# A message-passing transformer block on one core: the counter that frees the gather ring and the one-hot tiles is changed

### What does this kernel compute?

```python
xn = _layernorm(x)                                  # x: 6250 x 512
h = relu(xn @ W1 + b1)                              # 6250 x 256, the hidden rows
h = h @ W2 + b2
agg = segment_sum(h[dst], src, num_segments=6250)   # 100,000 edges
x = x + (h + agg) + mix(xn)                         # mix: linear attention and an MLP
x = x + ffn(_layernorm(x))                          # a wavelet step with a small MLP
```

### Which lines change?

GpSimd waits for a free ring place, and ScalarE for a free one-hot tile, on `g_add` instead of `g_mm`. The numbers waited for stay the same: the place or the tile was free when TensorE's last product that reads it had ended, and is now free when VectorE has added that product. All else is the same.

```diff
@@ GpSimd, gathers(end): before the two gathers into a ring place @@
                     if r >= RING:
-                        pool.wait_ge(g_mm, last_pair(r - RING) + 2)
+                        pool.wait_ge(g_add, last_pair(r - RING) + 2)
@@ ScalarE, one_hots(q): before the one-hots of batch q @@
                 if q > 1:
-                    act.wait_ge(g_mm, BP * (q - 1) + 1)
+                    act.wait_ge(g_add, BP * (q - 1) + 1)
```

### What did one profiled run look like?

How to read it: one execution, slowest core, us unless ns; L and a number is a source line. 1 busy time by engine, 2 the same in 40 slices (tenths; PEclk the granted TensorE clock), 3 DMA queues, 4 the chain that set the end, 5 groups by cost and what they waited for, 6 DMA issues and landing times.

```text
span 1766.7 us, 26852 instructions
## 1 busy us (share of the span) xinstructions
PE 1564.8 (89%) x8883; PEld 1266.4 (72%) x8883; DVE 1138.0 (64%) x2523; ACT 821.5 (47%) x1896; POOL 1000.0 (57%) x1057
## 2 busy tenths in 40 slices
PE   4999999898888999998999987898999887789896
PEld 3778877787667778777788766777777776466664
DVE  5899999997345566545555553655555544478786
ACT  2234445454364434434534564655554554355452
POOL 3023443344777667775777777767676766456610
PEclk9999999999999899999999988999899988799998
DMA  6024222222345555555555575555555654566542
GB/s 193 13 68 128 86 93 88 88 88 82 115 128 163 173 153 172 179 170 156 167 178 182 147 218 182 178 172 184 168 185 172 183 173 146 153 205 206 195 166 76
DMA packets 88683, 263.65 MB, mean 149 GB/s; under 512 B 18555, under 2 KB 20603, under 8 KB 88546
## 3 DMA queue, kind: packets, MB, share of 16 engines
q1 hardware_dynamic: 47490, 149.05, 24.8%
q0 software_dynamic: 41056, 112.88, 22.9%
HBM read 210.64 MB, written 44.90 MB: 145 GB/s over the span
## 4 chain that ended last, share of the span: by engine, by line
PE 38%; DMA 25%; DVE 18%; ACT 8%; issue 6%; POOL 4%; SPq 1%; DVEq 0%; POOLq 0%; ACTq 0%
DMA sb_step<-y_rows 9%; DVE sb_weights L1546 6%; DMA z_rows<-sb_step 6%; DMA sb_step<-sb_acc 4%; DMA sb_step<-x_t 4%; PE bank L1007 4%; PE bank L973 3%; PE bank L975 3%; PE bank L974 3%; ACT sb_weights L1357 2%; PE bank L1075 2%; PE bank L1076 2%; PE bank L1077 2%; DVE sb_step L1727 2%; PE turn_bank L935 1%
## 5 line engine op out<-in xcount | busy, mean ns | idle before, releaser
L671 POOL DMA_INDIRECT sb_weights<-hidden_rows,sb_weights x830 | 827.7, 997 | 386.7 <-issue 220.0
L1357 ACT ACTIVATE sb_weights<-sb_const,sb_weights 128x125 f16<-128x125 f16 x880 | 266.5, 389 | 65.8 <-PE turn_bank L937 65.8
L1853 DVE TENSOR_TENSOR sb_acc<-sb_acc,turn_bank 125x257 f32 x220 | 92.4, 420 | 143.3 <-PE turn_bank L937 134.9
L1853 DVE TENSOR_TENSOR sb_acc<-sb_acc,bank 125x257 f32 x220 | 92.3, 420 | 125.1 <-PE bank L937 112.5
L1546 DVE TENSOR_TENSOR sb_weights<-sb_weights 128x512 f32<-128x512 f32 (+3 forms) x256 | 164.4, 684 | 3.6
L1275 ACT ACTIVATE sb_step<-sb_step 125x256 f32<-125x256 f32 x100 | 48.9, 504 | 210.9 <-DVE sb_step L1719 210.2
L638 POOL TENSOR_SCALAR sb_const<-sb_const 125x2 f32<-125x2 f32 x25 | 9.6, 383 | 238.9 <-ACT sb_step L1259 238.9
L776 PE MATMUL bank<-sb_w_parts,sb_x_high 128*125 128x512 f32 (+1 forms) x400 | 139.2, 348 | 0.0
L778 PE MATMUL bank<-sb_w_parts,sb_x_low 128*125 128x512 f32 (+1 forms) x400 | 135.2, 338 | 0.0
L777 PE MATMUL bank<-sb_w_parts,sb_x_high 128*125 128x512 f32 (+1 forms) x400 | 135.0, 338 | 0.0
L1361 ACT ACTIVATE sb_weights<-sb_weights,sb_const 128x1000 f16<-128x1000 f16 x110 | 124.2, 1129 | 3.6
(11 more groups left out here) (364 smaller groups left out, 4330.3 us busy)
## 6 DMA issues: line engine op xcount, KB each, us to landing
sb_step<-x SPq DMA_DIRECT2D x63, 500.0 KB
sb_step<-x_t SPq DMA_DIRECT2D x50, 500.0 KB, 6.6
sb_weights<-hidden_rows,sb_weights POOLq DMA_INDIRECT x830, 4.5
y_rows<-sb_step SPq DMA_DIRECT2D x25, 500.0 KB
sb_step<-y_rows SPq DMA_DIRECT2D x25, 500.0 KB
z_rows<-sb_step SPq DMA_DIRECT2D x25, 500.0 KB
sb_step<-z_rows SPq DMA_DIRECT2D x13, 504.0 KB
out<-sb_step SPq DMA_DIRECT2D x13, 500.0 KB
```

The source lines that it names most:

```text
L671: pool.indirect_dma_start(out=ring[:, r % RING * 2 + h, 0:HID], out_offset=None, in_=table, in_offset=bass.IndirectOffsetOnAxis(ap=row_of[ ...
L1357: mm = act.activation(hit[q % 2][:, i, :], iota_h[:, :], ACT.Abs, bias=less_lane[:, q * BP + i // 2, i % 2:i % 2 + 1])
L1853: dve.tensor_tensor(dst, dst, (BE, BH)[n % 2][0:P, 0:RW], ALU.add).then_inc(g_add, 1)
```

### What were the times without the change?

| | |
|---|---|
| time, median of 3 | 1770.65 us (1767.32 to 1774.35) |
| the profiled execution's own time | 1768.66 us |
| its span in the profile | 1766.7 us |
| TensorE matmuls busy | 1564.8 us, 89% of the span |
| VectorE busy | 1138.0 us, 64% |
| GpSimd busy | 1000.0 us, 57% |
| ScalarE busy | 821.5 us, 47% |
| the chain that ended last | PE 38%, DMA 25%, DVE 18%, ACT 8%, issue 6%, POOL 4% |
| mean granted TensorE clock | 0.953 of full speed |

### Faster or slower?

The edit cost 0.74% of the run time.

The changed kernel takes 1782.91 us, median of 13 executions (1774.9 to 1795.61), against 1770.65 us before (13 executions, 1765.39 to 1776.38). The ratio is 1.0074, 95% interval 1.0052 to 1.0097: slower by 12 us, 0.74%. The forecast's range (1767 to 1784 us) holds it; its likeliest case, no change beyond 0.5%, does not.

The account below looks back on a forecast made before the run. The prediction took TensorE, busy 89% of the span, as the bound. Nothing for the later ring refill and about 3 us (0.2%) for later one-hots gave 1773 us expected, between 1767 and 1784 us.

Parts of the forecast that it names:

- likeliest case: Whole kernel: time stays within 0.5% of the kernel before, expected at 1773 us; chance 0.72.
- the path over the ring: GpSimd's wait for a free ring place before gathers, met 110 times: a refill 0.45 us later was to cost nothing.
- Both waits end 0.45 us later: GpSimd's ring wait and ScalarE's one-hot wait: each ends one addition later, some 0.45 us, read from a tail group.
- A later refill of the ring costs nothing, as it is twelve groups ahead: GpSimd's gathers: places are twelve groups ahead and TensorE hardly waits for rows, so 0.45 us later costs nothing.
- TensorE bounds the stages where the change acts: Stages with edge work: TensorE, busy 89% of the span, is the bound, and edge work is filler between its products.
- ScalarE's later one-hots cost about 3 us, and 19 us at worst: One-hot tiles: half of TensorE's 14 waits lengthen by 0.45 us, about 3 us; at worst 25 waits of 0.75 us, 19 us.
- ScalarE's later idling takes the delay up: ScalarE: most of 11 us of later one-hots is absorbed by its next idling, as before the transposed q copy, 209.9 us.
- The sum: Whole kernel: 7 times 0.45, about 3 us or 0.2%, all from one-hots, nothing from the ring.
- The rival named for a slower kernel: VectorE busy elsewhere, additions lagging 1 us and more, passed on by ScalarE: 19 us, 1790 us; slower by over 0.5%, chance 0.21.

### Why the forecast held the time but not its likeliest case

**The main cause.** The kernel became 12.3 us (0.74%) slower for the most part because ring places in the MLP stage come free later. With GpSimd's ring wait alone changed the kernel took 1779.15 us (ratio 1.0050, 1.0031 to 1.0069); with it changed in the MLP stage only, 1778.65 us (1.0054, 1.0036 to 1.0073).

That stage is bound by a loop through DMA transfers: the store of the z rows, then the x and y loads behind it, then ScalarE's norm rows, and so to the next store but one. The store leg is counted from the z store's issue to the x load's, the load leg from the y load's issue to the norm rows. GpSimd's pause moved out of the stretch in which the loads run (2.15 us of pauses in a load leg before, 1.52 us after) into the store leg (0.16 and 2.09 us), so that 1039 instead of 902 KB of gathered rows move beside the loads. The load leg grew from 12.06 to 12.60 us. The store leg grew from 10.33 to 10.73 us with fewer gathered bytes in it (1021 instead of 1108 KB), as the load under way at its issue ended later; the rest of it did not grow (5.21 and 5.05 us). The step went from 17.59 to 18.02 us, the stage from 436.5 to 444.9 us. The granted clock over the stage was not lower (0.92 of full speed before, 0.93 after).

That the range of 1767 to 1784 us holds the measured time is luck as far as the mechanism goes: the path over the ring stood in the forecast at nothing. The profiled execution of the changed kernel was 7 us slower than that of before, so about 5 us of the medians' difference lie in executions that left no records.

**Both waits end 0.45 us later.** This is the step that failed first. The number was read from one group of the tail, where VectorE stood waiting for the product. From the end of a group's product to the end of its addition the kernel before already has 1.5 us on average over all 440 groups, and 3.7 and 3.8 us for two of the six groups of an MLP step. In the changed kernel the mean of the MLP stage is 2.2 us, and it is 4.1 and 4.2 us for these two, since VectorE's program has a wait for gelus ahead of these additions. Two engines that meet at a semaphore in the mean do not meet within 0.45 us at each group. With these two additions moved ahead of the gelus the lags fell to 0.6 and 0.8 us and the changed kernel took 1778.3 us (ratio 1.0035, 1.0017 to 1.0054), about half of the loss back; the same move in the kernel before changed nothing (1773.0 us, ratio 1.0010, 0.9993 to 1.0027).

**A later refill of the ring costs nothing, as it is twelve groups ahead.** Half right. TensorE indeed never waited for gathered rows in the MLP stage, before or after: the full ring does hide the lateness from its consumer. What was left out is that the gathers are also traffic. The same chain of waits that gave PE 38% gave DMA 25%, with the y load at the head of the list, and in the MLP stage the y load and the z store are 32.6% and 22.9% of it; the forecast said "TensorE bounds the stages where the change acts" from its 89% busy share and never asked what bounds the MLP stage. Shown is that the cost is in this stage, that it goes with the ring wait and that the DMA legs, and only they, grew. That gathered bytes lengthen these legs is shown too: with gathers that move half of each row, in the same number and with the same waits, the store leg fell from 10.33 to 8.49 us and the load leg from 12.06 to 11.41 us, legs in which TensorE, whose clock rose too, has no part. That the changed place of the gathers within the step does it is argued from the records, not shown by a run, as none moved the gathers by other means. The load leg goes with the gathered bytes beside it: 12.06 to 12.08 us with 892 to 902 KB where the ring waits go by products, 12.60 to 12.68 us with 1039 to 1056 KB where they go by additions, 12.22 us with 899 KB with the two additions moved; and from step to step of the kernel before the correlation is 0.96. Half-size gathers did not settle it: waits by additions there left the MLP stage as it was (402.8 and 402.3 us), but GpSimd had hardly a pause left in that stage to move, and the kernel as a whole still lost 10.7 us. The Trainium skill, Trainium Kernel Development and Optimization, section Key Constraints, says that transfers issued from the queues of SyncE, ScalarE and GpSimd all run on the same 16 DMA engines and interleave; the shorter legs with half-size gathers agree with it.

**ScalarE's later one-hots cost about 3 us, and 19 us at worst.** Too high both ways. ScalarE's idling before one-hots did grow (65.8 to 87.2 us), but with the one-hot wait alone changed the kernel took 1773.76 us, ratio 1.0005 (0.9985 to 1.0025). The wait for one-hots on TensorE's weight loads was 21.6 us before and 23.0 us after; that of its matmuls, which the forecast left out, 13.6 and 14.6 us. That ScalarE's later idling takes the delay up was the part of the forecast that held: in the changed kernel it waited 201.4 us ahead of the copy of the transposed q, where it had waited 209.9 us.

**The sum.** It had the right sign and the wrong place: 3 us over the one-hots, nothing over the ring; measured are 12.3 us, of which the ring wait alone gives 7 to 9. The rival named for a slower kernel (ending at 1790 us; VectorE busy with other work when a product ends, the addition lagging by over 1 us) had the cause of the lag right and passed it on through the wrong engine.

**What stays open.** Why the change as a whole measured 0.74% where the ring part has 0.50% and the one-hot part 0.05%: the intervals allow the sum, and no run was made for a joint effect. Of the changed kernel with the two additions moved, 5.3 us over the kernel before with the same move are unexplained, as its MLP step was nearly as short (17.72 and 17.66 us). And with half-size gathers the waits by additions still cost 10.7 us (1720.62 instead of 1709.9 us), none of it in the MLP stage: 4.4 us in the tail, where VectorE waited 10.4 us instead of 1.2 us for roots that GpSimd computes behind its gathers, and 3.9 us in the second pass, for which no row was found and which is no more than that stage varied with whole rows (490.6 to 495.0 us); the rest lies outside these stages. With whole rows the same wait for roots grew from 2.7 to 15.6 us, and the tail kept its length (219.4 and 219.8 us).

### What carries over to other kernels?

When a wait is moved to a later counter, measure the lag between the two counters at every place in the program, not where both engines happen to wait for each other: the lag holds whatever the later engine's program puts ahead of its count. And a helper whose consumer never waits for it can still cost time through what it shares: ask which transfers lie on the chain of waits of each stage, and whether the helper's transfers, moved in time, will now run beside them.

### What did the runs show of the hardware that was not expected?

Halving the bytes of each gather, with the same number of gathers, left GpSimd's time for one at about 1 us (190.61 us for 190 gathers in a stretch of 250 us of the MLP stage, 188.20 us for 191 in 280 us of the kernel before), but the granted clock of TensorE in that stage rose from 0.92 to 0.99 of full speed, with TensorE busy 89% and 90% of the stretch. Why is open: the bytes moved fell (178 to 144 GB/s), and the low halves that TensorE multiplied were zeros as well. The faster MLP stage (402.8 instead of 436.5 us) is therefore not the DMA legs' doing alone; of a turn of the loop they gave 1.84 and 0.65 us, and the leg from the norm rows to the store, in which TensorE works, 0.65 us. From the profiles by stretch (start to end, length, then busy time of PE, PEld, DVE, ACT and POOL with counts, granted clock, DMA share, GB/s), the kernel before:

```profile
1180.00:1460.00 280.00, 248.67 (x1646) 211.95 (x1644) 147.47 (x256) 151.50 (x344) 188.20 (x191) 0.92 0.57 178
```

and with half-size gathers and waits by products:

```profile
1180.00:1430.00 250.00, 224.85 (x1586) 191.50 (x1584) 142.47 (x248) 145.00 (x331) 190.61 (x190) 0.99 0.49 144
```
